# Loading the next group's rows of x inside the chunk loop instead of at the head of the group

## The diff under test

The load, conversion and transposes at the head of a group stay for the first group only. For every later group they are issued in the chunk loop of the group before, one 128-token block at a time: after the last stage of iteration `tt` the new function `prefetch_x(tt)` loads block `tt` of the next group over the block of `xtm` and `xbst` that chunk `tt` has used, and puts 8 transposes into `xfm`. The two loads each wait for the end of chunk `tt`'s layer norm, and the converting load no longer waits for the f32 load. The number of transfers and their sizes are the same; the two loads of each block are the same instructions as before.

```diff
@@ -326,20 +326,23 @@
 
     for g in (range(NGR) if phases != 'W' else []):
         t0 = g * GT
-        k.W('q', k.q)
-        for tt in range(4):
-            k.dma(xtm[:, tt * 1024:(tt + 1) * 1024], x_d[t0 + tt * 128: t0 + (tt + 1) * 128, :])
-        k.W('g', k.q)
-        k.W('g', k.hnf)
-        for tt in range(4):
-            k.gdma(xbst[:, tt * 1024:(tt + 1) * 1024], x_d[t0 + tt * 128: t0 + (tt + 1) * 128, :])
-        k.W('q', k.g)
-        k.W('q', k.t)
-        for tt in range(4):
-            for ic in range(8):
-                k.dma(xfm[:, ic * GT + tt * 128: ic * GT + (tt + 1) * 128],
-                      xbst[:, tt * 1024 + ic * 128: tt * 1024 + (ic + 1) * 128],
-                      transpose=True)
+        if g == 0 or phases != 'full':
+            k.W('q', k.q)
+            for tt in range(4):
+                k.dma(xtm[:, tt * 1024:(tt + 1) * 1024],
+                      x_d[t0 + tt * 128: t0 + (tt + 1) * 128, :])
+            k.W('g', k.q)
+            k.W('g', k.hnf)
+            for tt in range(4):
+                k.gdma(xbst[:, tt * 1024:(tt + 1) * 1024],
+                       x_d[t0 + tt * 128: t0 + (tt + 1) * 128, :])
+            k.W('q', k.g)
+            k.W('q', k.t)
+            for tt in range(4):
+                for ic in range(8):
+                    k.dma(xfm[:, ic * GT + tt * 128: ic * GT + (tt + 1) * 128],
+                          xbst[:, tt * 1024 + ic * 128: tt * 1024 + (ic + 1) * 128],
+                          transpose=True)
 
         k.W('t', k.q)
         k.W('t', k.v)
@@ -921,6 +924,23 @@
         seqs = {tt: seqpost_stages(g, tt, t0, grp) for tt in range(CPG)}
         for st in pres[0]:
             st()
+        def prefetch_x(tt):
+            nt0 = (g + 1) * GT
+            pv = SD[('POSTV', g * CPG + tt)]
+            k.Wv('q', k.v, pv)
+            k.dma(xtm[:, tt * 1024:(tt + 1) * 1024],
+                  x_d[nt0 + tt * 128: nt0 + (tt + 1) * 128, :])
+            k.Wv('g', k.hnf, k.hnf.v)
+            k.Wv('g', k.v, pv)
+            k.gdma(xbst[:, tt * 1024:(tt + 1) * 1024],
+                   x_d[nt0 + tt * 128: nt0 + (tt + 1) * 128, :])
+            k.Wv('q', k.g, k.g.v)
+            k.Wv('q', k.t, grp['t'])
+            for ic in range(8):
+                k.dma(xfm[:, ic * GT + tt * 128: ic * GT + (tt + 1) * 128],
+                      xbst[:, tt * 1024 + ic * 128: tt * 1024 + (ic + 1) * 128],
+                      transpose=True)
+
         for tt in range(CPG):
             a = pres[tt + 1] if tt + 1 < CPG else []
             b = seqs[tt]
@@ -933,6 +953,8 @@
                 else:
                     a[ia]()
                     ia += 1
+            if phases == 'full' and g + 1 < NGR:
+                prefetch_x(tt)
 
     esA.close()
     k.barrier()
```

## The computation

```python
x = layernorm(x + gated_delta_attention(x))   # stage A of the kernel
x = layernorm(x + bitlinear_ffn(x))           # stage B

def gated_delta_attention(x):                 # per batch row
    mixed = silu(causal_conv4(x @ W_qkv.T))   # q, k: 8 heads x 64; v: 16 heads x 64
    z, beta = x @ W_z.T, sigmoid(x @ W_b.T)
    g = -exp(A_log) * softplus(x @ W_a.T + dt_bias)
    for t in range(4096):                     # state S: 64 x 64 per head
        S = S * exp(g[t])
        S = S + outer(k[t], (v[t] - S.T @ k[t]) * beta[t])
        o[t] = S.T @ (q[t] / 8)
    return rmsnorm(o * silu(z)) @ W_out.T
```

## The kernel as it stood

| | |
|---|---|
| time, median of 2 runs | 12497.49 us (12497.16 to 12497.83) |
| the profiled execution's own time | 12459.14 us |
| its span on the slowest core (core 0) | 12457.6 us (cores 12347.9 to 12457.6) |
| busy over the span, core 0 | PE 33%, DVE 37%, ACT 15%, POOL 3% |
| chain that ended last | PE 30%, DVE 28%, DMA 16%, SP's queue 11%, ACT 7%, issue 6% |
| TensorE idle before the mix (line 353), 8 groups | 1054.8 us, of which the first group 578.2 us |

### Its profile

The page is one execution under the profiler, slowest core; times in us unless marked ns, Lnnn a source line. Parts: engine busy times, 40 slices in busy tenths (PEclk is TensorE's granted clock), DMA queues, the critical chain, the costliest instruction groups (busy, mean ns, idle before and its releaser), DMA issues.

```text
span 12457.6 us, 85518 instructions; the slowest of 8 cores (12347.9 to 12457.6 us)
## 1 busy us (share of the span) xinstructions
PE 4142.4 (33%) x24162; PEld 2360.5 (19%) x24162; DVE 4569.0 (37%) x16848; ACT 1889.9 (15%) x6560; POOL 416.2 (3%) x611
## 2 busy tenths in 40 slices
PE   0123323223233233232233233201155455555554
PEld 0012112112122122122122122101122222222221
DVE  0034334334334334334334334304433444343444
ACT  0022122122122122122121121220000000000000
POOL 0000000000000000000000000000011100111111
PEclk9955555555555555555555555555577777777777
DMA  1100000000000100100000000142222222222222
GB/s 32 36 19 15 24 19 15 24 18 15 25 17 13 27 17 14 27 16 14 27 16 14 27 16 15 37 156 90 89 90 91 91 79 79 86 91 91 91 91 86
DMA packets 369924, 572.91 MB, mean 46 GB/s; under 512 B 240402, under 2 KB 241426, under 8 KB 368434
## 3 DMA queue, kind: packets, MB, share of 16 engines
q0 software_dynamic: 93552, 327.26, 8.3%
q1 hardware_dynamic: 275906, 240.19, 6.2%
HBM read 503.79 MB, written 42.47 MB: 44 GB/s over the span
## 4 chain that ended last, share of the span: by engine, by line
PE 30%; DVE 28%; DMA 16%; SPq 11%; ACT 7%; issue 6%; DVEq 2%; ACTq 0%; POOL 0%; POOLq 0%
SPq L70 10%; DMA wdk<-wdts 5%; DVE pw L654 5%; DVE Einc L669 5%; PE pbig L1240 4%; PE pbig L1244 4%; PE pbig L664 3%; PE pbig L646 3%; DMA repG<-bcast 2%; PE pbig L649 2%; PE pbig L353 2%; PE psolA L1196 2%; DVE etmp L525 2%; PE psolB L1196 2%; DVEq L25 2%
## 5 line engine op out<-in xcount | busy, mean ns | idle before, releaser
L654 DVE CAST pw<-pbig 128x128 bf16<-128x128 f32 x3072 | 644.2, 283 | 794.8 <-PE pbig L649 706.4
L1196 PE MATMUL psolA<-wdk,hqfm 128*128 128x512 bf16 x1024 | 550.5, 538 | 831.8 <-DVE ot L1337 419.9
L669 DVE TENSOR_TENSOR Einc<-Einc,pbig 128x128 bf16<-128x128 bf16 x3072 | 642.7, 281 | 487.3 <-PE pbig L664 486.7
L659 ACT ACTIVATE pw<-pbig 128x128 bf16<-128x128 f32 x2560 | 469.1, 304 | 1987.7 <-PE pbig L649 1987.7
L664 PE MATMUL pbig<-Einc,pw 128*128 128x128 bf16 x3072 | 388.4, 306 | 742.2 <-DVE pw L654 742.2
L353 PE MATMUL pbig<-xfm,wqkvT 128*128 128x512 bf16 x1024 | 239.8, 399 | 1054.8 <-DMA xfm<-xbst 1054.8
L1196 PE MATMUL psolB<-wdk,hqfm 128*128 128x512 bf16 x1024 | 551.7, 539 | 0.0
L646 PE MATMUL pbig<-pw 128*128 128x128 bf16 x2560 | 323.5, 306 | 653.6 <-DVE Einc L669 653.6
L1240 PE MATMUL pbig<-wgT,xqfm 128*128 128x512 bf16 x2048 | 493.3, 384 | 48.0 <-DVE xqfm L1223 48.0
L1244 PE MATMUL pbig<-wuT,xqfm 128*128 128x512 bf16 x2048 | 485.5, 380 | 0.0
L73 POOL DMA_DIRECT2D wdk<-wdts x512 | 364.3, 712 | 3362.9 <-PE psolB L1196 2971.0
(11 more groups left out here) (218 smaller groups left out, 7863.7 us busy)
## 6 DMA issues: line engine op xcount, KB each, us to landing
wdk<-wdts POOLq DMA_DIRECT2D x512, 512.0 KB, 4.7
repG<-bcast SPq DMA_DIRECT2D x128, 512.0 KB
h<-wd SPq DMA_DIRECT2D x12, 2048.0 KB
xtm<-x SPq DMA_DIRECT2D x32, 512.0 KB
x1s<-otm SPq DMA_DIRECT2D x32, 512.0 KB, 2.6
h<-wg SPq DMA_DIRECT2D x8, 2048.0 KB
hqfm<-wg POOLq DMA_DIRECT2D x8, 2048.0 KB, 8.2
h<-wu SPq DMA_DIRECT2D x8, 2048.0 KB
```

The costliest lines, as they stand in the source:

```text
L654: chvb(ch, *[(lambda e, i=i: e.tensor_copy(out=pw[:, (2 * i) * 128:(2 * i + 1) * 128], in_=pbig[:, i * 128:(i + 1) * 128])) for i in range ...
L659: chsb(ch, *[(lambda e, i=i: e.activation(out=pw[:, (2 * i + 1) * 128:(2 * i + 2) * 128], in_=pbig[:, 1024 + i * 128: 1024 + (i + 1) * 128 ...
L669: chvb(ch, *[(lambda e, i=i, x=x: e.tensor_add(out=x, in0=x, in1=pbig[:, i * 128:(i + 1) * 128])) for i, x in enumerate(xs)])
L1196: r = e.matmul(psolA[:] if oc == 0 else psolB[:], lhsT=hqfm[:, (pi % 2) * 4096 + kk * 128: (pi % 2) * 4096 + (kk + 1) * 128], rhs=wdk[:, p ...
```

## Expected

The prediction took the bare chain of waits at group heads, mostly SP's issue of transposes, as the bound. From 12497 us it took 295 us, 42 us at each of seven heads, giving 12205 us, range 12165 to 12270 us.

## Measured

The edit saved 2.5% of the run time.

| | before | after |
|---|---|---|
| time, median | 12472.29 us (12436.91 to 12582.85, 10 runs; the two known at the prediction gave 12497.49) | 12168.03 us (12134.03 to 12217.43, 11 runs) |
| ratio of after to before | | 0.975, 95% interval 0.9724 to 0.9776 |
| the profiled execution's own time | 12459.14 us | 12199.02 us |
| its span, slowest core | 12457.6 us (core 0) | 12197.4 us (core 7) |
| span of core 0 | 12457.6 us | 12123.7 us |

The change takes 2.5% off. The end of stage A is read on each core as the start of the last instruction of its last layer norm (line 900 before, 903 after); it comes 293 us earlier on average, between 260 us (core 7) and 314 us (core 1). The slowest cores of the two profiled executions differ, so core 0 is compared with core 0 here.

A forecast was written before the change was run, and what follows sets the result against it.

The forecast's parts named there:

- What is left at a head: At each later group's head: one block's converting load 6 us, 8 transposes 10 us, landing 2.5 us; 18 to 19 us, not 61.
- The size of the saving: At the heads of seven groups: 42 us saved at each, 295 us in all.
- Three blocks that cost nothing: Behind the solves' stages: three blocks of 17 us of SP each disappear in its 100 us average wait for Gtm.
- The danger named: In SP's in-order queue: blocks delay the next chunk's small transfers 17 us each, about 360 to 410 us, giving about 12590 us.
- The dropped wait: At the head: the remaining block's converting load no longer waits for the f32 load and takes an estimated 6 us.
- The clock: At the mix after the head: its clock of 0.94 should not be lost behind a shorter gap.
- The base: Whole kernel before the change: the starting time from two known runs, median 12497.49 us, from which the saving was taken.

## Review

### Why the prediction was right in the mechanism and the saving, and 37 us off in the time

The main cause, first: at the head of seven groups TensorE had nothing to do while x was loaded, converted and transposed, and the largest part of that was SyncE (SP), the queue that issues the transfers, issuing 32 transposing transfers at 1.27 us each. The change does three of the four 128-token blocks earlier, while the solves run and SP has nothing to do. From the end of the last layer norm to the next mix it took 61 us before and 17.9 us after; on core 0 TensorE's wait at the seven heads fell from 476.6 to 174.4 us, and the end of stage A, averaged over the cores, from 8039.3 to 7746.6 us.

- **What is left at a head.** The prediction put it at 18 to 19 us: 6 us for one block's converting load, 10 us for 8 transposes, 2.5 us until the last has landed. It is 17.9 us: 5.9 us until the data is there, 10.0 us of issue, 1.5 us from the end of the issue to the mix, and half a microsecond before the load is issued. With the last block left out altogether, so that its tokens were computed from old rows, the mix started 0.25 us after the norm, and stage A ended 129 us, or seven times 18.4 us, earlier than with the change. Nothing else held the mix back.
- **The size of the saving.** Predicted: 42 us at each of seven heads, 295 us. Measured: 293 us at the end of stage A, 304 us between the medians of whole runs (12472.29 and 12168.03 us); the interval of the ratio stands for 279 to 344 us.
- **Three blocks that cost nothing.** The prediction let them disappear in SP's wait for `Gtm`, the next chunk's summed gates, which its small transfers need. That was right for two of them: on core 0 this wait fell from 3213.3 to 2975.9 us, 17 us for each of 14 blocks. The third stands in SP's order ahead of the group's last chunk, behind which no further chunk of the group asks for small transfers, and it came out of SP's wait for that chunk's output (115.9 us less on core 0). The prediction did not name that wait, so for the third block it came out right by luck. Doing the hidden blocks twice left the end of stage A where it was (7747.4 and 7746.6 us), so there was room for more than double.
- **The danger named.** It was that SP's order makes the next chunk pay 17 us a block, and that the kernel becomes slower than before. It did not come about, but it was no idle fear: with two blocks of each of seven groups made to wait for `Gtm` and put directly ahead of the next chunk's small transfers, 14 in all, stage A ended 210 us later than with the change, 15.0 us a block, and the ratio was 0.9934 instead of 0.975.
- **The dropped wait.** The converting load no longer waits for the f32 load, and the prediction counted on that for the one block left. For the whole gain it is of little account: with that wait alone dropped and all four blocks still at the head, the kernel took 12428.9 us, 0.9975 of the kernel before, since the two loads side by side needed 16.3 us where one behind the other they needed 18.5 us, with the 16 DMA engines busy for 0.88 of the time side by side and 0.81 and 0.74 in a row. The Trainium skill gives a reason in its page "DMA: Bandwidth & Descriptors", section "Issuing engines are not separate DMA queues": transfers started by different engines run on the same 16 DMA engines and interleave, so that starting them together saves only the issuing time. These traces agree, with those 16.3 against 18.5 us. The section adds that the issuing time is usually small beside the transfer; for these transposes it is the other way round, 40.6 us of issue for 32 of them, and 1.5 us from the end of the last issue to the mix (2460.5 to 2461.9 us before the change).
- **The clock.** That the mix keeps its clock behind a shorter gap was right: 0.95 over its first 30 us after 17.9 us, 0.94 after 61 us.
- **The step that failed: the base.** The predicted 12205 us is 12497 us less 295 us, and 12497 us was the median of two runs. Ten runs of the same kernel gave a median of 12472.29 us, from 12436.91 to 12582.85 us, and 17 more gave 12463.57 us. Of the 37 us between 12205 and 12168.03 us, 25 are the base, 9 the saving, which was within its interval, and the rest rounding. With 12463.57 us as the base the same 295 us would have given 12168.6 us. The measured median lies 3 us above the lower end of the range (12165 us), and the ratio of 0.975 applied to the median of the ten runs of before gives 12160 us, below it. The range reached 40 us downwards and 65 us upwards; the scatter of the kernel before was as large as that by itself. The two runs hid it because they fell 0.7 us apart, but the profiled execution of the same kernel, known at the prediction too, had taken 12459.14 us, 38 us less, and the prediction left that out.

Where that scatter lies, the two profiled executions show in part. On core 7 the unchanged stage B took 4323 us before (end of stage A at 8031.8 of 12355.1 us) and 4426 us after (7771.7 of 12197.4 us). Beside these 102 us, the matmuls of the down projection were busy 94 us longer. The two groups of its line on core 7, before and then after:

```profile
L1196 PE MATMUL psolB<-wdk,hqfm 128*128 128x512 bf16 x1024 | 510.2, 498 | 0.0
L1196 PE MATMUL psolA<-wdk,hqfm 128*128 128x512 bf16 x1024 | 508.1, 496 | 800.4 <-DVE ot L1337 420.2 <-DMA wdk<-wdts 374.0 <-DVE hqfm L1296 4.7
```

```profile
L1218 PE MATMUL psolB<-wdk,hqfm 128*128 128x512 bf16 x1024 | 556.6, 544 | 0.0
L1218 PE MATMUL psolA<-wdk,hqfm 128*128 128x512 bf16 x1024 | 555.8, 543 | 839.0 <-DVE ot L1359 420.0 <-DMA wdk<-wdts 413.9 <-DVE hqfm L1318 4.7
```

The windows view of core 7 over the rest of stage B, before and then after, shows a granted clock of 0.75 and of 0.73 on average:

```profile
9600.00:12355.00 2755.00, 1415.65 (x6015) 597.60 (x6013) 1158.55 (x2331) 223.44 (x314) 293.09 (x413) 0.75 0.27 89
```

```profile
9340.00:12197.00 2857.00, 1482.78 (x6047) 620.29 (x6045) 1159.99 (x2339) 223.12 (x314) 297.03 (x418) 0.73 0.26 87
```

These matmuls ran at two speeds. The trace of core 7 gives for the 2048 of them 624 ns on average where the granted clock over the matmul was 0.5, and 377 ns where it was 1.0, in the execution before; after the change these were 625 and 378 ns. What differed was how many got which: 915 ran at 0.5 and 987 at 1.0 before, 1277 and 610 after. The 362 more at 0.5, each 247 ns longer, make 89 of the 94 us, so the longer matmuls are the clock's.

On core 0 it went the other way, 4405 us before and 4378 us after, and the mean of the eight cores is 4361 and 4380 us, so this is no effect of the change that these profiles could show. What sets the clock of stage B on a core in one execution was not tested, and how much of the scatter between runs without a profile comes from it is not shown.

### What to carry to other kernels

Where loads or transposes stand bare between two stages, look in the issuing queue's waits for a long one that ends well before the data is needed, and put the issue in front of that wait: what decides is the place in the queue's order, and the same blocks that were free ahead of the wait cost 15 us each behind it. Count transposing transfers by their number on the issuing queue, not by their bytes: eight transposes of 32x128 at the start of this kernel took SP 1.23 us each (median), as long as those of 128x128 with four times the bytes. Do not expect two loads started together to finish much sooner than in a row (16.3 us here, and 18.5 us). A forecast in microseconds needs the scatter of the kernel before in its range; two runs that agree within 1 us do not show it (they gave 12497.49 us, and 17 later runs a median of 12463.57 us).

### What was not expected of the hardware

- The same instructions of stage B ran at different speed on different cores and in different executions: the down projection's matmuls took from 496 to 539 ns on average in the profile before and from 505 to 547 ns in the one after, depending on the core. On core 7 one matmul took 624 ns at the lower clock and 377 ns at the higher one, in the profile before.
- Two loads that were expected to overlap hardly did: the f32 load and the converting load of four blocks took 16.3 us together and 18.5 us in a row.
- Converting loads issued by GpSimd in the middle of the solves, with VectorE busy, were hardly slower than in the bare gap. On core 0, from the issue of a block's converting load to its first transpose, 20 of the 21 hidden blocks took 5.7 to 6.4 us and one 7.7 us; the seven at the heads took 5.8 to 6.2 us. The Trainium skill's page "SBUF — State Buffer", section "SBUF: two separate sides", warns that some modes of VectorE keep GpSimd from writing the descriptors of such a transfer. Whether such a mode ran beside these loads is not shown; if it did, it held none of them up by more than about 2 us, in a place where it does not count.
